# First turn's image statistics: batches of 12, 12 and 8, and three images read by ScalarE

## The chip, the cores and the metric

The kernel runs on one core of a Trainium2 chip. A core has five engines with queues of their own: TensorE (PE, matrix products), VectorE (DVE), ScalarE (ACT), GpSimdE (POOL) and SyncE (SP), which here issues every transfer; they meet only at semaphores. The metric is the device time of one execution in microseconds (us), as the median of several runs. One more execution is recorded by the hardware profiler; all rows below are of that one.

## The reference

x is 32 images of 1024 positions and 128 channels, in float32. Two residual layers are applied, each on a group normalization of its input (32 groups of 4 channels, mean and variance over all positions of an image):

```python
x = x + _L0_conv_ref(_gn(x), L0_conv_accumulators)
x = x + _L1_conv_ref(_gn(x), ...)

def _gn(v, G=32, eps=1e-05):
    g = v.reshape(B_, H_, W_, G, C_ // G)
    m = jnp.mean(g, axis=(1, 2, 4), keepdims=True)
    s = jnp.var(g, axis=(1, 2, 4), keepdims=True)
    return ((g - m) / jnp.sqrt(s + eps)).reshape(v.shape)
```

The first layer has weights of its own for each position: `log(exp(x - max) @ exp(log_w - max))` plus the maxima, with w normalized over its input channels. The second is an attention among the 1024 positions of each image, with a layer norm and a leaky ReLU behind it.

## The kernel before

X holds all images in SBUF, channels on the 128 partitions, 32 images of 1024 columns behind each other. Three stages follow on each other.

**First turn of statistics.** SyncE issues 16 loads of two images each (L272), then the first four of the 64 weight chunks of 1 MiB (L277, `Wt`, four slots). VectorE reads each image as it lands, in two pieces of 512 columns (`piece`, L688, BATCH_NORM_STATS2). A piece leaves six numbers per channel in `st`: for its even and its odd elements each a count, a mean and a sum of squared deviations. Images are closed in batches, here 16, 10 and 6 images (`BATCHES`, entries 0 to 2; entries 3 and 4 are the second turn's). To close a batch takes four steps, written by hand between pieces of later loads: `batch_sums` adds the means (L710), TensorE adds them over the four channels of a group (`sum_groups`, L1097); `batch_squares` takes the mean, the deviations of the parts' means, their squares and the sums (L716 to L731), and TensorE adds again; `batch_variances` makes the variance (L737), ACT the inverse root by Ln and Exp (`roots`, L451 and L453); `batch_scales` refines it and leaves each image's factor and offset in `RS` and `NB` (L746 to L754). The steps of batch 0 stand after loads 7, 8 and 9, those of batch 1 after loads 12, 13 and 14, those of batch 2 behind the last load. ACT runs in its queue, for each batch: the roots, a wait for the scales, and one exponential of 128 columns per image (`exps`, L457) into `ET[:, 0]`, the first 128 positions.

**First layer.** 64 chunks of 16 positions. For chunk c TensorE makes the sums of the weights (L1110), the products with the exponentials (L1120), and two chunks later the transposes (L1131). The first products wait for the exponentials of all 32 images. ACT makes four exponentials of the next 128 positions and the logarithm of a chunk (L465), GpSimdE a difference (L378), VectorE adds into X (L783), and from the 18th chunk on the second turn's statistics run beside. SyncE issues the load of chunk c + 4 when the products of chunk c are done, for the slot that they have left.

**Attention.** It begins when all chunks are in X and the first four images of the second turn are closed, and runs image by image, in the same way before and after.

Of the kernel before, what the change touches and what calls it, by code (L numbers as in the profile page):

```python
# [10 lines left out]
ACT = mybir.ActivationFunctionType  # L11
AX = mybir.AxisListType

P = 128
B = 32
NPOS = 1024
# [19 lines left out]
IPL = B // LOADS  # L36
PIECES = (2, 4)
NS = 12

BATCHES = ((0, 0, 16), (0, 16, 26), (0, 26, 32), (1, 0, 4), (1, 4, 32))  # L40


TT = NPOS // P
# [19 lines left out]
def build(nc, x, acc, adj_w, aff_w, aff_b, ln_g, ln_b, out, norm_rows, factor_rows):  # L63
    ctx = ExitStack()
    with ctx:
        def sem(name):
            return ctx.enter_context(nc.semaphore(name))

        def sb(name, shape, dt=F32, c=ctx):
            return c.enter_context(nc.sbuf_tensor(name, shape, dt))  # L70

        X = sb("X", [P, B, NPOS])
# [9 lines left out]
        gsum = sb("gsum", [P, B])  # L82
        RS = sb("RS", [P, B])
        NB = sb("NB", [P, B])
        flag = sb("flag", [1, 1], I32)

        l0 = ExitStack()

        st = sb("st", [P, B, PIECES[1], 6], c=l0)
# [14 lines left out]
        col = sb("col", [P, 1], c=tmp)  # L104
        dev = sb("dev", [P, B, PIECES[1], 2], c=tmp)
        tmp.close()
        ET = sb("ET", [P, 2, B, GP], c=l0)
# [50 lines left out]
        image_loaded = [sem(f"image_loaded{i}") for i in range(LOADS)]  # L158
        weights_loaded = [sem(f"weights_loaded{i}") for i in range(WS)]
        stat_pieces = sem("stat_pieces")  # L160
        away_read = sem("away_read")
        stat_steps = sem("stat_steps")
        stat_sums = sem("stat_sums")
# [80 lines left out]
        def place(b):  # L244
            return b if b < B - AWAY else b - (B - AWAY)
# [197 lines left out]
        def _(act):  # L443
# [4 lines left out]
            def roots(i):  # L448
                _, lo, hi = BATCHES[i]
                act.wait_ge(stat_steps, NS * i + 8)  # L450
                act.activation(yr[:, lo:hi], vv[:, lo:hi], ACT.Ln).then_inc(stat_roots, 1)  # L451
                act.wait_ge(stat_roots, 2 * i + 1)
                act.activation(yr[:, lo:hi], yr[:, lo:hi], ACT.Exp, scale=-0.5).then_inc(stat_roots, 1)  # L453

            def exps(g, images):
                for b in images:
                    act.activation(ET[:, g % 2, b, :], X[:, b, g * GP:(g + 1) * GP], ACT.Exp,  # L457
                                   bias=NB[:, b:b + 1], scale=RS[:, b:b + 1]).then_inc(exps_ready, 1)

            def logs(c):  # L460
# [3 lines left out]
                u = c % 2  # L464
                act.activation(LL[:, u, :, :], PS[:, 2 * u:2 * u + 2, :], ACT.Ln).then_inc(logs_ready, 1)  # L465


            act.wait_ge(flag_ready, 1)
            for i in range(3):
                roots(i)  # L470
                act.wait_ge(stat_steps, NS * (i + 1))
                exps(0, range(*BATCHES[i][1:]))
            per = B // GCH
            for c in range(NCH):
                g, i = divmod(c, GCH)
# [6 lines left out]
            def token_squares(b):  # L482
# [5 lines left out]
                else:  # L488
                    if b == BATCHES[3][2]:
                        act.wait_ge(stat_steps, 5 * NS)  # L490
                    act.wait_ge(nT_ready, b - 1)
                    act.wait_ge(values_made, 2 * (b - 1))
                if b == B - AWAY:
                    act.wait_ge(returned, 16 * AWAY)
                act.activation(ZT[b % 2], X[:, place(b), :], ACT.Square, bias=NB[:, b:b + 1], scale=RS[:, b:b + 1])\
                    .then_inc(sq_ready, 1)
# [175 lines left out]
        def _(dve):  # L672
# [13 lines left out]
            def piece(turn, m, b):  # L686
                w = NPOS // PIECES[turn]
                return dve.bn_stats(st[:, b, m, :], X[:, b, m * w:(m + 1) * w])  # L688

            def parts(i):  # L690
                turn, lo, hi = BATCHES[i]
                return st[:, lo:hi, 0:PIECES[turn], :].rearrange("p b m (e s) -> p b m e s", s=3)
# [3 lines left out]
            def deviation(i, away):  # L696
                turn, lo, hi = BATCHES[i]
                pieces = PIECES[turn]
                if away:
                    return room[4][:, 5 * QH:5 * QH + 8 * (hi - lo)].rearrange("p (b m e) -> p b m e", m=pieces, e=2)  # L700
                if turn:
                    return dev[:, lo:hi, :, :]
                return st[:, lo:hi, 2, 0:4].rearrange("p b (m e) -> p b m e", e=2)

            def batch_sums(i):
                _, lo, hi = BATCHES[i]
                dve.wait_ge(stat_pieces, i + 1)
                if i:
                    dve.wait_ge(stat_sums, 2 * i)
                dve.tensor_reduce(gsum[:, lo:hi], parts(i)[:, :, :, :, 1], AX.XY, ALU.add).then_inc(stat_steps, 1)  # L710

            def batch_squares(i, away=False):
                turn, lo, hi = BATCHES[i]
                pieces, at, d = PIECES[turn], NS * i, deviation(i, away)
                dve.wait_ge(stat_sums, 2 * i + 1)
                dve.tensor_scalar(mean[:, lo:hi], sums_of(i)[:, lo:hi], 1.0 / (2 * pieces * GC), None, ALU.mult)\  # L716
                    .then_inc(stat_steps, 1)
                if away:
                    dve.wait_ge(spilled[4], 16)
                    dve.wait_ge(away_read, 1)  # L720
                dve.wait_ge(stat_steps, at + 2)
                dve.tensor_tensor(d, parts(i)[:, :, :, :, 1],
                                  mean[:, lo:hi].unsqueeze(2).unsqueeze(3).broadcast_to([P, hi - lo, pieces, 2]),
                                  ALU.subtract).then_inc(stat_steps, 1)
                dve.wait_ge(stat_steps, at + 3)
                dve.tensor_tensor(d, d, d, ALU.mult).then_inc(stat_steps, 1)
                dve.wait_ge(stat_steps, at + 4)
                dve.tensor_reduce(gvar[:, lo:hi], d, AX.XY, ALU.add).then_inc(stat_steps, 1)
                dve.tensor_reduce(gsum[:, lo:hi], parts(i)[:, :, :, :, 2], AX.XY, ALU.add).then_inc(stat_steps, 1)
                dve.wait_ge(stat_steps, at + 6)  # L730
                dve.scalar_tensor_tensor(out=gsum[:, lo:hi], in0=gvar[:, lo:hi], scalar=float(NPOS // (2 * pieces)),  # L731
                                         in1=gsum[:, lo:hi], op0=ALU.mult, op1=ALU.add).then_inc(stat_steps, 1)

            def batch_variances(i):
                _, lo, hi = BATCHES[i]
                dve.wait_ge(stat_sums, 2 * i + 2)
                dve.tensor_scalar(vv[:, lo:hi], sums_of(i)[:, B + lo:B + hi], 1.0 / (NPOS * GC), GN_EPS, ALU.mult, ALU.add)\  # L737
                    .then_inc(stat_steps, 1)

            def batch_scales(i):  # L740
# [12 lines left out]
                dve.wait_ge(stat_steps, at + 11)  # L753
                dve.scalar_tensor_tensor(out=NB[:, lo:hi], in0=mean[:, lo:hi], scalar=-1.0, in1=RS[:, lo:hi],  # L754
                                         op0=ALU.mult, op1=ALU.mult).then_inc(stat_steps, 1)

            for i in range(LOADS):
                dve.wait_ge(image_loaded[i], 16)
                for b in range(i * IPL, (i + 1) * IPL):
                    for m in range(PIECES[0]):  # L760
                        done = piece(0, m, b)
                if (i + 1) * IPL in [hi for _, _, hi in BATCHES[0:3]]:
                    done.then_inc(stat_pieces, 1)

                for at, batch in ((7, 0), (12, 1)):
                    if i == at:
                        batch_sums(batch)
                    if i == at + 1:
                        batch_squares(batch)
                    if i == at + 2:  # L770
                        batch_variances(batch)
                        batch_scales(batch)
            batch_sums(2)
            batch_squares(2)
            batch_variances(2)
# [37 lines left out]
            def tokens(b):  # L813

                dve.wait_ge(n2_made, b + 1)
                dve.tensor_scalar(ZT[b % 2], X[:, place(b), :], RS[:, b:b + 1], NB[:, b:b + 1], ALU.mult, ALU.add)\
                    .then_inc(z_ready, 1)
# [172 lines left out]
            def general():  # L990
                with dve.Fori(0, B) as b:
# [3 lines left out]
                    def step(i):  # L995
                        dve.wait_ge(g_dve, d + i)

                    dve.tensor_scalar(ZB[:, :], xb, RS[:, bass.ds(b, 1)], NB[:, bass.ds(b, 1)], ALU.mult, ALU.add)\
                        .then_inc(g_dve, 1)
# [82 lines left out]
        def _(pe):  # L1082
# [11 lines left out]
            def sum_groups(i, h):  # L1094
                _, lo, hi = BATCHES[i]
                pe.wait_ge(stat_steps, NS * i + (1, 7)[h])
                pe.matmul(sums_of(i)[:, h * B + lo:h * B + hi], same_group[:, :], gsum[:, lo:hi], start=True, stop=True)\  # L1097
                    .then_inc(stat_sums, 1)
# [287 lines left out]
```

## Time and profile before

| | us |
|---|---|
| median of three runs | 1130.65 |
| lowest and highest | 1130.39, 1132.24 |
| profiled execution, its own time | 1132.57 |
| profiled execution, its span | 1130.8 |
| TensorE busy in the span | 1048.1 (93%) |
| ScalarE busy | 915.3 (81%) |
| VectorE busy | 829.1 (73%) |
| GpSimdE busy | 554.1 (49%) |

The busy shares are means over three stages with different limits, so they tell little on a change at the start; the views by stretches of time below do. The span runs from the first to the last instruction of the profiled execution. A time in a row counts from the start of that span.

### The profile page before, as it was taken

How to read it: one execution, taken by the hardware profiler on the slowest of the kernel's cores; microseconds unless marked ns; L12 is line 12 of the kernel's file. 1: busy time of each engine (PE TensorE's matmuls, PEld its weight loads, DVE VectorE, ACT ScalarE, POOL GpSimd, SP SyncE). 2: the span in 40 equal slices, each digit the busy share in tenths (PEclk: the TensorE clock that was granted, in tenths of full speed). 3: DMA queues.
4: the chain of work that ended last, by engine and by line, in shares of the span. 5: the costliest groups of instructions: out<-in, count | busy, mean ns of one | idle time of the engine just before them, and what ended most of it. 6: DMA issues, size and time to landing. Idle time of an engine off the chain costs nothing.

```text
span 1130.8 us, 20986 instructions
## 1 busy us (share of the span) xinstructions
PE 1048.1 (93%) x7392; PEld 792.4 (70%) x7392; DVE 829.1 (73%) x1577; ACT 915.3 (81%) x1806; POOL 554.1 (49%) x391
## 2 busy tenths in 40 slices
PE   0189999959999999999999999999999999999995
PEld 0155555547777777777777777777777777777773
DVE  7822555588777777777777788787777777777776
ACT  0499999537888888888888888888888888888885
POOL 0044455503455555555555555555555555555543
PEclk9999999969999999999999999999999999999998
DMA  8979999830122222224322222222222222222213
GB/s 356 391 307 377 416 409 396 336 131 20 66 76 82 79 76 76 76 77 144 131 82 76 76 76 77 79 90 81 87 78 79 82 76 75 76 83 78 75 57 95
DMA packets 46903, 158.15 MB, mean 140 GB/s; under 512 B 5848, under 2 KB 6732, under 8 KB 36556
## 3 DMA queue, kind: packets, MB, share of 16 engines
q1 hardware_dynamic: 46796, 156.78, 37.2%
q8 instruction: 61, 1.00, 0.4%
q14 instruction: 46, 0.38, 0.1%
HBM read 136.45 MB, written 20.31 MB: 139 GB/s over the span
## 4 chain that ended last, share of the span: by engine, by line
PE 85%; DVE 7%; DMA 5%; ACT 1%; issue 1%; POOL 1%; SPq 0%; POOLq 0%; DVEq 0%; ACTq 0%
PE PS L1143 23%; PE PS L1144 21%; PE PS L1145 21%; DMA Wt<-acc 5%; PE PS L1161 5%; PE PS L1120 4%; DVE st L688 4%; PE PS L1110 3%; PE PS L1155 3%; PE PS L1131 2%; PE PS L1149 2%; DVE Pl L856 0%; PE PS L1178 0%; POOL hl L397 0%; ACT ET L457 0%
## 5 line engine op out<-in xcount | busy, mean ns | idle before, releaser
L856 DVE TENSOR_TENSOR Pl<-PS,Ph 128x512 fp32r<-128x512 f32 x512 | 347.5, 689 | 109.9 <-ACT PS L533 104.6
L533 ACT ACTIVATE PS<-PS 128x512 f32<-128x512 f32 x512 | 302.4, 601 | 0.5 <-PE PS L1145 0.5
L532 ACT ACTIVATE Ph<-PS 128x512 fp32r<-128x512 f32 x384 | 229.3, 597 | 55.1 <-PE PS L1145 54.8
L1143 PE MATMUL PS<-Ph,hh 128*128 128x512 f32 x512 | 210.4, 411 | 0.8 <-DVE Pl L856 0.8
L1143 PE MATMUL PS<-uTh,nTh 128*128 128x512 f32 x512 | 200.7, 392 | 0.0
L1144 PE MATMUL PS<-Pl,hh 128*128 128x512 f32 x512 | 200.4, 391 | 0.0
L412 POOL TENSOR_TENSOR X<-X 128x512 f32<-128x512 f32 x62 | 79.4, 1281 | 246.5 <-DVE X L878 246.5
L1145 PE MATMUL PS<-Ph,hl 128*128 128x512 f32 x512 | 200.0, 391 | 0.0
L1144 PE MATMUL PS<-uTl,nTh 128*128 128x512 f32 x512 | 199.9, 391 | 0.0
L1145 PE MATMUL PS<-uTh,nTl 128*128 128x512 f32 x512 | 199.9, 390 | 0.0
L378 POOL TENSOR_TENSOR LL<-LL 128x512 f32<-128x512 f32 x64 | 82.6, 1291 | 141.8 <-ACT LL L465 141.8
L1143 PEld LDWEIGHTS PS<-Ph,hh 128*128 128x128 f32 x512 | 96.1, 188 | 44.9 <-issue 25.5
L404 POOL TENSOR_TENSOR X<-X 128x512 f32<-128x512 f32 x63 | 81.5, 1293 | 89.7 <-DMA NU<-factor_rows 89.7
L783 DVE TENSOR_TENSOR X<-PS,X 128x512 f32<-128x512 f32 x64 | 44.3, 692 | 97.1 <-PE PS L1131 97.1
L1143 PEld LDWEIGHTS PS<-uTh,nTh 128*128 128x128 f32 x512 | 96.2, 188 | 21.3
L1145 PEld LDWEIGHTS PS<-Ph,hl 128*128 128x128 f32 x512 | 96.1, 188 | 21.3
L1145 PEld LDWEIGHTS PS<-uTh,nTl 128*128 128x128 f32 x512 | 96.3, 188 | 21.1
L1144 PEld LDWEIGHTS PS<-uTl,nTh 128*128 128x128 f32 x512 | 96.2, 188 | 20.9
L1144 PEld LDWEIGHTS PS<-Pl,hh 128*128 128x128 f32 x512 | 96.4, 188 | 16.3
L457 ACT ACTIVATE ET<-X,NB,RS 128x128 f32<-128x128 f32 x256 | 104.4, 484 | 2.6 <-DVE NB L754 2.6
L397 POOL TENSOR_TENSOR hl<-X,hh 128x512 fp32r<-128x512 f32 x64 | 83.2, 1301 | 35.8 <-ACT hh L522 35.8
L561 ACT ACTIVATE X<-X,lbc,gcol 128x512 f32<-128x512 f32 x63 | 52.5, 833 | 58.9 <-POOL X L406 58.9
(126 smaller groups left out, 1708.6 us busy)
## 6 DMA issues: line engine op xcount, KB each, us to landing
Wt<-acc SPq DMA_DIRECT2D x64, 1024.0 KB, 7.5
X<-x SPq DMA_DIRECT2D x16, 1024.0 KB, 19.7
out<-X SPq DMA_DIRECT2D x64, 256.0 KB, 2.0
X<-factor_rows SPq DMA_DIRECT2D x63, 256.0 KB, 3.0
NU<-factor_rows SPq DMA_DIRECT2D x63, 256.0 KB, 3.5
SQ<-norm_rows SPq DMA_DIRECT2D x31, 512.0 KB, 3.6
out<-X SPq DMA_DIRECT2D x6, 512.0 KB, 4.7
X<-out SPq DMA_DIRECT2D x6, 512.0 KB, 6.4
```

The source lines that it names most:

```text
L378: pool.tensor_tensor(LL[:, c % 2, 0, :], LL[:, c % 2, 0, :], LL[:, c % 2, 1, :], ALU.subtract)\
L397: pool.tensor_tensor(hl[:, s, :, :].rearrange("p t c -> p (t c)"), hf[:, e, :], hh[:, s, :, :].rearrange("p t c -> p (t c)").bitcast(F32), ...
L404: pool.tensor_tensor(fac_of(n), out_of(n), fac_of(n), ALU.mult).then_inc(output_weighted, 1)
L412: pool.tensor_tensor(xv, xv, out_of(n), ALU.add).then_inc(residual_added, 1)
L457: act.activation(ET[:, g % 2, b, :], X[:, b, g * GP:(g + 1) * GP], ACT.Exp, bias=NB[:, b:b + 1], scale=RS[:, b:b + 1]).then_inc(exps_ready, 1)
L532: act.activation(Ph[:, g % RING, :], sl, ACT.Exp, scale=SHARP)
L533: act.activation(sl, sl, ACT.Exp, scale=SHARP).then_inc(weights_ready, 1)
L856: dve.tensor_tensor(Pl[:, r, :], SL[r], Ph[:, r, :].bitcast(F32), ALU.subtract)\
L1143: pe.matmul(out_, lh, rh, start=start, stop=False)
L1144: pe.matmul(out_, lh, rl, start=False, stop=False)
L1145: return pe.matmul(out_, ll, rh, start=False, stop=stop)
L1161: last = pe.matmul(w[:, t * C:(t + 1) * C], z[:, (e * HT + t) * C:(e * HT + t + 1) * C], Ac[:, :], start=True, stop=True)
```

## The change

The first turn is closed in batches of 12, 12 and 8 images. Batch 0 is closed after loads 5, 6 and 7, batch 1 after loads 11, 12 and 13, batch 2 at the end as before. VectorE no longer reads images 13, 17 and 25. ACT makes their entries of `st` in a new function `statistics`: a pass over the 1024 columns with the sum of all (accum_out), the negated mean, the mean written to the four parts of the two pieces, a pass with the squared deviations from the mean and their sum, and a quarter of that written to the four parts. Each step waits for the one before. The results of both passes themselves go to `ET[:, 1]`, which nobody reads. Image 13 stands ahead of the roots of batch 0 in ACT's queue, image 17 behind them, image 25 ahead of the roots of batch 1. VectorE's sums of batch 1 wait until images 13 and 17 are done, those of batch 2 until image 25 is.

```diff
-BATCHES = ((0, 0, 16), (0, 16, 26), (0, 26, 32), (1, 0, 4), (1, 4, 32))
+BATCHES = ((0, 0, 12), (0, 12, 24), (0, 24, 32), (1, 0, 4), (1, 4, 32))
+
+BY_ACT = (13, 17, 25)
+ACT_UPTO = (0, 2, 3)
...
+            def statistics(j):
+
+                b = BY_ACT[j]
+                total, mean_, square = [asum[:, 3 * j + i:3 * j + i + 1] for i in range(3)]
+                slots = st[:, b, 0:PIECES[0], :].rearrange("p m (e s) -> p m e s", s=3)
+                dump = ET[:, 1, 0:8, :].rearrange("p b n -> p (b n)")
...
+                act.wait_ge(image_loaded[b // IPL], 16)
+                if j:
+                    act.wait_ge(act_steps, 5 * j)
+                act.activation(dump, X[:, b, :], ACT.Identity, accum_out=total).then_inc(act_steps, 1)
+                act.wait_ge(act_steps, 5 * j + 1)
+                act.activation(mean_, total, ACT.Copy, scale=-1.0 / NPOS).then_inc(act_steps, 1)
+                act.activation(slots[:, :, :, 1], spread(total), ACT.Copy, scale=1.0 / NPOS).then_inc(act_steps, 1)
+                act.wait_ge(act_steps, 5 * j + 3)
+                act.activation(dump, X[:, b, :], ACT.Square, bias=mean_, accum_out=square).then_inc(act_steps, 1)
+                act.wait_ge(act_steps, 5 * j + 4)
+                act.activation(slots[:, :, :, 2], spread(square), ACT.Copy, scale=1.0 / (2 * PIECES[0]))\
+                    .then_inc(act_steps, 1)
...
             for i in range(3):
+                if i == 0:
+                    statistics(0)
+                if i == 1:
+                    statistics(2)
                 roots(i)
+                if i == 0:
+                    statistics(1)
                 act.wait_ge(stat_steps, NS * (i + 1))
                 exps(0, range(*BATCHES[i][1:]))
...
                 dve.wait_ge(stat_pieces, i + 1)
+                if i in (1, 2):
+
+                    dve.wait_ge(act_steps, 5 * ACT_UPTO[i])
...
-                    for m in range(PIECES[0]):
-                        done = piece(0, m, b)
+                    if b not in BY_ACT:
+                        for m in range(PIECES[0]):
+                            done = piece(0, m, b)
...
-                for at, batch in ((7, 0), (12, 1)):
+                for at, batch in ((5, 0), (11, 1)):
```

ScalarE's queue from the start to the exponentials of the second batch, before. ET is the tile of exponentials, yr the roots, vv the variances, NB and RS offsets and factors; the semaphores it waits for stand in brackets:

```order
L446 ACTIVATE squares,col<-PS 128x128 [waits setup_products]
L451 ACTIVATE yr<-vv 128x16 [waits stat_steps,flag_ready]
L453 ACTIVATE yr<-yr 128x16 [waits stat_roots]
L457 ACTIVATE ET<-X,NB,RS 128x128 [waits stat_steps]
L457 ACTIVATE ET<-X,NB,RS 128x128 x15
L451 ACTIVATE yr<-vv 128x10 [waits stat_steps]
L453 ACTIVATE yr<-yr 128x10 [waits stat_roots]
L457 ACTIVATE ET<-X,NB,RS 128x128 [waits stat_steps]
L457 ACTIVATE ET<-X,NB,RS 128x128 x9
```

The same queue with the change, from the roots of batch 0 to those of batch 1 (asum holds the sums of `statistics`; the lines are those of the changed file, where L456 is `roots` and L462 `exps`):

```order
L456 ACTIVATE yr<-vv 128x12 [waits stat_steps]
L458 ACTIVATE yr<-yr 128x12 [waits stat_roots]
L485 ACTIVATE ET,asum<-X 128x1024 [waits act_steps,image_loaded8]
...
L492 ACTIVATE st<-asum 128x4 [waits act_steps]
L462 ACTIVATE ET<-X,NB,RS 128x128 [waits stat_steps]
L462 ACTIVATE ET<-X,NB,RS 128x128 x11
L485 ACTIVATE ET,asum<-X 128x1024 [waits act_steps,image_loaded12]
L487 ACTIVATE asum<-asum 128x1 [waits act_steps]
L488 ACTIVATE st<-asum 128x4
L490 ACTIVATE ET,asum<-X,asum 128x1024 [waits act_steps]
L492 ACTIVATE st<-asum 128x4 [waits act_steps]
L456 ACTIVATE yr<-vv 128x12 [waits stat_steps]
```

Between roots and exponentials, and again between exponentials and the next roots, stand five instructions that wait for an image. VectorE's queue around the closing of batch 0, before (gsum and gvar are sums, vv the variance; BN_STATS is a piece):

```order
L688 BN_STATS st<-X 128x6 x32
L710 TENSOR_REDUCE gsum<-st 128x16
L688 BN_STATS st<-X 128x6 x4
L716 TENSOR_SCALAR mean<-PS 128x16
L722 TENSOR_TENSOR st<-st,mean 128x16x4
L726 TENSOR_TENSOR st<-st 128x16x4
```

And with the change (L722 is the piece, L747 the sums, L753 the mean):

```order
L722 BN_STATS st<-X 128x6 [waits image_loaded5]
L722 BN_STATS st<-X 128x6 x3
L747 TENSOR_REDUCE gsum<-st 128x12 [waits stat_pieces]
L722 BN_STATS st<-X 128x6 [waits image_loaded6]
L722 BN_STATS st<-X 128x6
L753 TENSOR_SCALAR mean<-PS 128x12 [waits stat_sums]
```

The sums come after 24 pieces instead of 32, and two pieces, those of image 12, stand between them and the squares (from the mean on) instead of four.

## Rows read from the trace of the kernel before

**Rows 1.** The page: the chain's shares by engine, and the DMA engines' busy tenths in 40 slices.

```profile
DMA  8979999830122222224322222222222222222213
...
PE 85%; DVE 7%; DMA 5%; ACT 1%; issue 1%; POOL 1%; SPq 0%; POOLq 0%; DVEq 0%; ACTq 0%
```

**Rows 2.** The chain of waits, 0 to 66 us: start, length, what ended last.

```profile
8.69 14.31 DVE st L688 x24
...
23.01 2.47 DVE st L688 x4
...
28.25 2.38 DVE st L688 x4
...
31.83 2.38 DVE st L688 x4
...
35.69 7.14 DVE st L688 x12
...
43.05 2.38 DVE st L688 x4
...
46.52 2.38 DVE st L688 x4
...
50.19 2.48 DVE st L688 x4
...
56.82 2.42 ACT ET L457 x6
...
59.29 1.94 PE PS L1120 x32
```

**Rows 3.** Loads of x (load 6; 10 to 12; 15): issue times, then time to landing.

```profile
L272 SPq DMA_DIRECT2D X<-x x1: 440/440/440, 6.3 to 6.3; - x1
...
DMA to landing us min/median/max: 16.7/16.7/16.7
...
L272 SPq DMA_DIRECT2D X<-x x3: 445/486/4923, 8.4 to 9.4; - x3
...
DMA to landing us min/median/max: 24.6/27.1/29.1
...
L272 SPq DMA_DIRECT2D X<-x x1: 2114/2114/2114, 18.7 to 18.7; - x1
...
DMA to landing us min/median/max: 27.3/27.3/27.3
```

**Rows 4.** ScalarE in order of time, 0 to 160 us: start, length, group, idle before it.

```profile
35.72 6.26 ACT L457 ACTIVATE ET<-X,NB,RS 128x128 f32<-128x128 f32 x16 [0.87 <-DVE NB L754]
49.01 0.21 ACT L451 ACTIVATE yr<-vv 128x10 f32<-128x10 f32 x1 [7.03 <-DVE vv L737]
...
50.31 3.96 ACT L457 ACTIVATE ET<-X,NB,RS 128x128 f32<-128x128 f32 x10 [0.85 <-DVE NB L754]
```

**Rows 5.** ScalarE in order of time: an accumulator reading, and passes over 1024 columns.

```profile
8.00 0.19 ACT L446 ACTIVATION_READ_ACCUMULATOR squares<-PS 128x1 f32 x1
...
235.26 1.24 ACT L495 ACTIVATE ZB<-X,NB,RS 128x1024 f32<-128x1024 f32 x1 [0.82 <-DVE NB L754]
...
258.80 1.06 ACT L510 ACTIVATE nTh<-SQ 128x1024 fp32r<-128x1024 f32 x1
```

**Rows 6.** TensorE: products by line, 55 to 62.4 us; in order of time; 229 to 249 us.

```profile
L1120 PE MATMUL PS<-Wt,ET x36: 272/419/430, 59.3 to 62.3; 128*32 128x128 f32 x36
...
59.29 1.94 PE L1120 MATMUL PS<-Wt,ET 128*32 128x128 f32 x32 [2.12 <-ACT ET L457]
...
229.00:249.00 20.00, 10.51 (x40) 7.03 (x41) 17.75 (x52) 6.20 (x11) 0.00 (x0) 0.50 0.40 159
```

**Rows 7.** Stretches: length, busy PE, PEld, DVE, ACT, POOL, PEclk, DMA share, GB/s; weight issues.

```profile
55.00:59.00 4.00, 2.17 (x10) 0.42 (x10) 0.83 (x5) 2.59 (x8) 0.00 (x0) 1.00 0.01 2
...
130.00:200.00 70.00, 68.06 (x1195) 39.48 (x1188) 36.37 (x81) 67.09 (x136) 34.88 (x27) 1.00 1.00 405
...
L277 SPq DMA_DIRECT2D Wt<-acc x60: 327/328/328, 61.3 to 215.4; - x60
```

More of the change, by code:

```diff
@@ L84, in build @@
         NB = sb("NB", [P, B])
+        asum = sb("asum", [P, 3 * len(BY_ACT)])
         flag = sb("flag", [1, 1], I32)
@@ L160, in build @@
         stat_pieces = sem("stat_pieces")
+        act_steps = sem("act_steps")
         away_read = sem("away_read")
@@ L465, in logs, with spread @@
                 act.activation(LL[:, u, :, :], PS[:, 2 * u:2 * u + 2, :], ACT.Ln).then_inc(logs_ready, 1)
+            def statistics(j):
[3 more added lines that the diff above has]
+                dump = ET[:, 1, 0:8, :].rearrange("p b n -> p (b n)")
+                def spread(col):
+                    return col.unsqueeze(2).broadcast_to([P, PIECES[0], 2])
+                act.wait_ge(image_loaded[b // IPL], 16)
[10 more added lines that the diff above has]
+                    .then_inc(act_steps, 1)
             act.wait_ge(flag_ready, 1)
             for i in range(3):
+                if i == 0:
+                    statistics(0)
+                if i == 1:
+                    statistics(2)
                 roots(i)
+                if i == 0:
+                    statistics(1)
                 act.wait_ge(stat_steps, NS * (i + 1))
```

## The prediction

> **What bounds the kernel now.** I read the page first. Its chain is 85% TensorE and 7% VectorE, and its DMA row is full for eight slices of 28 us and thin after them [rows 1]. So there are three stages: statistics of x with VectorE as the bound, the first layer with the weight stream as the bound, and the attention with TensorE as the bound. The diff touches the first stage alone, so the chain of the first 66 us comes next [rows 2]. The reader is to see one engine in it: VectorE reads image after image (L688, two pieces of 512 columns each; four pieces, one load of two images, take 2.38 us, so one piece takes 0.595 us) from 8.69 us until 52.67 us. Then the last batch of six images is closed, which ends at 56.82 us, ACT writes six exponentials (56.82 to 59.24), and at 59.29 TensorE starts the first products.
>
> There is a second limit just beneath. The landing times of the loads of x [rows 3] are issue plus time to landing: load 6 at 6.3 + 16.7 = 23.0 us, load 10 at 33.0, load 11 at 8.9 + 27.1 = 36.0, load 12 at 38.5, load 15 at 18.7 + 27.3 = 46.0. Loads come every 2.5 us, VectorE needs 2.38 us for one, so in its first eight loads it is as fast as memory: the pieces of load 6 start at 23.01, the moment it lands, and take 2.47 instead of 2.38 us [rows 2]. It falls behind only by what closing batches costs, and by the end it is 4.2 us late (load 15 is read from 50.19, and landed at 46.0). What is taken from VectorE can thus win at most about those 4.2 us.
>
> What follows moves with the first products: SyncE issues the fifth weight chunk when they are done, at 61.3 us, the DMA engines stand from 55 to 59 us (share 0.01), and afterwards they are busy all the time (1.00 from 130 to 200 us) [rows 7]. The stage is one stream of 60 chunks that begins when the first products end, so I take a shift of that moment as a shift of the end.
>
> **The change part by part.**
> *Six pieces leave VectorE.* Images 13, 17 and 25 cost it 6 x 0.595 = 3.57 us.
>
> *Batches of 12, 12 and 8.* The same three closings remain, with 12 columns in place of 16 and 10. From the gaps in the chain [rows 2], a closing beside pieces costs VectorE, for 16 images, 0.27 (sums, to 28.25) + 1.20 (squares, 30.63 to 31.83) + 1.48 (variances and scales, 34.21 to 35.69) = 2.95 us, and for 10 images 0.22 + 1.09 + 1.29 = 2.60 us. For 12 I take 0.23 + 1.12 + 1.32 = 2.67 us. Against 2.95 + 2.60 the two give 5.34, 0.2 us less. The last closing costs 56.82 - 52.67 = 4.15 us for six images; for eight I add 0.05.
>
> *The new course of VectorE.* The first twelve images (24 pieces) end at 23.00 as now. Sums: 23.23. Image 12 alone: 24.42. Squares: 25.54. Load 7 (landed 25.5): 27.92. Variances, the roots and scales: 29.24. Image 16 alone: 30.43. Load 9: 32.81. Load 10 lands at 33.0: 35.38. Load 11 lands at 36.0, so VectorE stands 0.6 us: 38.38. Sums: 38.61. Image 24: 39.80. Squares: 40.92. Load 13 (at 41.0 by the pace of the loads): 43.4. Variances and scales: 44.7. Load 14: 47.1. Load 15: 49.5 with the 0.1 us that the last group also shows at 50.19. So the last piece ends at 49.55 instead of 52.67: 3.1 us won. The 3.57 + 0.2 on paper is cut by the two short stands for loads 10 and 11.
>
> *Tail.* 49.55 + 4.20 = 53.75 for the last scales. ACT then has eight exponentials instead of six, at 3.96 / 10 = 0.39 us each [rows 4], so 0.78 us of the gain goes back. First products at 53.75 + 2.47 + 0.78 = 57.0 against 59.29. **Sum: 3.1 - 0.05 - 0.78 = 2.3 us.** If VectorE weren't held for load 11 it would be 2.9; if the scales step costs 1.48 as for 16 images, in both batches (only the second lies behind load 11), 2.1.
>
> *ACT's new work.* One image is two passes over 1024 columns, one reading of the accumulator behind each, and three instructions of one or four columns. The trace has a Square over 1024 columns at 1.24 us and a Copy over 1024 at 1.06, and an accumulator reading at 0.19 us [rows 5]; small instructions of ACT take 0.21 [rows 4]. Lower bound: 1.06 + 1.24 + 3 x 0.21 = 2.9, if the readings hide. Upper: 2 x 1.24 + 2 x 0.19 + 3 x 0.21 + 4 waits of 0.05 = 3.7. I take 3.4, between the two. Is it hidden? Image 13 lands at 23.0, done at 26.4; the first roots behind it are wanted at 28.0. Image 17 starts behind those roots at 28.5 and is done at 31.9; the second sums want it at 38.4. Twelve exponentials run from there to 36.6. Image 25 lands at 38.5, done at 41.9; the roots behind it are wanted at 43.4. So the smallest cover is 1.5 us, and the price is nothing. Now ACT stands in those places: it waits 7.03 us before the second roots at 49.01 [rows 4]. The new waits of VectorE on ACT's steps end long before VectorE comes to them. The exponentials of the second batch (12 x 0.39 = 4.7 from 44.7) end at 49.4, and the last roots are wanted at 52.6. That ACT reads X beside VectorE costs nothing: twelve pieces beside sixteen exponentials take 7.14 / 12 = 0.595 each, as they do alone, 14.31 / 24 [rows 2, 4].
>
> *TensorE's clock.* The granted clock of the profile stands at full around the start of the products (1.00 from 55 to 59 us, [rows 7]), yet half of their first matmuls take 419 ns or more, and the shortest 272 [rows 6]: the first set, 1.94 us of it, ran at the low one of TensorE's two levels (1.2 and 2.4 GHz), and the second, from 62.3 us, at the high one. Ahead of them TensorE had stood for 2.12 us [rows 6], between the sums of the first chunk and the products. With the change this stand grows by the two exponentials to about 2.9 us, and all starts 2.3 us earlier. I take the cost of the low level as unchanged. Bounds: a rise that doesn't move with the work comes 2.3 us later in it, and half of that, 1.15 us, is lost; an earlier one wins about as much, since the low stretch lasts at most 3 us from 59.3. The same holds at the turn between the stages, where from 229 to 249 us the granted clock is 0.50 while TensorE is busy half the time [rows 6].
>
> The Trainium skill, TensorE: Matmul & The Clock Gate (Part 1), says that the chip's look at TensorE's activity runs freely and isn't started by the kernel, so that the same kernel ends its slow matmuls earlier or later from run to run. By that, the later rise is a thing of single runs, not of the change, and the sum stays at 2.3; a rise tied to the launch would leave 1.2.
>
> **The rivals.**
> *A, the clock rises later in the work*: 2.3 - 1.15 = 1.2 us, 1129.5. For it: a longer stand ahead of the products. Against: the stretch before them (sums of the first chunk) is as long as before. The mirror image, an earlier rise, gives 1127.2.
> *B, the gain is swallowed by the weight stream*: its time isn't fixed. from the first of the 60 issues at 61.3 to the last at 215.4 are 59 steps of 2.61 us [rows 7], while the loads of x need 2.5; if it loses 2 us by chance of memory the result is 1130.3. For: its rate is 405 GB/s in 130 to 200 us [rows 7], and nothing says why. Against: it starts earlier, at the same state of its four slots.
> *C, slower*: ACT becomes the bound of the statistics. Let S be the time of one image. The first group ends at 23.0 + S; from S = 5.0 on the roots wait for it and end at 23.5 + S; the second group ends at 23.5 + 2S, the twelve exponentials at 28.2 + 2S, the third group at 28.2 + 3S, and the roots that VectorE wants at 43.4 are late by 3S - 15.2. The gain is gone at S = 5.8, and the result is slower by over 0.2% from S = 6.6 (the 2.3 lost and 2.3 more: 1132.9 and above). The rows give 2.9 to 3.7, so it takes twice the price, as by a pass with accumulation at half speed or a table load at each change of function. The one table load of the kernel and the mix of Square, Copy and Ln speak against it.
> *D, it doesn't do what it says*: VectorE's pieces would be fewer but its end the same if the loads of x landed later than in this execution. Each 1 us later costs 1 us of the gain from load 11 on; it runs into A and B.
>
> **How the numbers follow.** The profiled execution took 1132.57 us with a span of 1130.8, and the three runs' median is 1130.65, 1.9 below it. Its forecast is 1132.57 - 2.3 = 1130.3; the median's, 1130.65 - 2.3 = **1128.3**. About 0.2% is what a measurement of this kernel tells from no change, and 0.2% below is 1128.4: the forecast sits on the bound. Chances: the sum as it stands, within 0.6 us, 0.60; A 0.16, its mirror 0.08; B and D 0.10; C 0.06. Faster by over 0.2%: somewhat over half of the first, and the mirror, 0.45. Within: 0.49. Slower: 0.06. The range leaves out C and the far end of B: 1126.9 to 1130.6, which takes in the 1.9 us by which the runs of before differ.
>
> **What would show it.** VectorE's pieces end at 49.5 (right) or near 52 (wrong). A stand of VectorE of 0.4 to 0.8 us for load 11 near 35.4. ACT's group on one image 2.9 to 3.7 us, its second roots following the variances within 0.2 us; a VectorE stand of over 0.7 us ahead of its scales, ended by ACT, is C. Eight exponentials from 53.8, the first products at 57.0 +- 0.3. The first weight issue behind them at 59.0 and the last at 213.1; if the last is later by less than 1.8 us against before, B. Matmuls of the products at the low level for some 3 us from the first (moved with the work) or for 5 us (A). The prediction is wrong if the first products start after 58 us, or if they start at 57 and the end doesn't follow.

## The result, and the profile after

| | before | with the change |
|---|---|---|
| median, 22 runs each | 1130.73 us | 1127.61 us |
| lowest and highest | 1127.73, 1135.80 | 1125.73, 1132.08 |
| profiled execution, its time | 1132.57 | 1127.59 |
| its span | 1130.8 | 1125.9 |

The ratio is 0.9977, with a 95% interval of 0.9966 to 0.9987: 2.6 us faster, between 1.5 and 3.8 (the two medians in the table lie 3.1 us apart, inside that interval). The forecast was 2.3 us less and 1128.3 us; the measured median lies 0.7 us below it, inside the range. The gain is clear of zero, but not of the 0.2% bound on which the forecast sat: the interval reaches from 0.13% to 0.34%. In the 22 runs of each kernel the spread (8.1 and 6.4 us) is two to three times the gain, and the two profiled executions differ by 4.9 us of span, twice the gain. So the profile says where things stand, and the many runs what they are worth.

The chain of waits of the changed kernel, 0 to 66 us (start, length, what ended last; answers to [rows 2]):

```profile
8.23 25.26 DMA X<-x
33.49 0.02 issue
33.51 2.47 DVE st L722 x4
...
38.51 0.22 DVE gsum L747
38.73 1.19 DVE st L722 x2
...
41.05 2.39 DVE st L722 x4
...
49.59 0.02 issue
...
53.81 3.19 ACT ET L462 x8
57.00 0.04 issue
57.05 1.94 PE PS L1158 x32
58.98 1.71 PE PS L1148 x8
60.69 1.34 PE PS L1158 x32
```

VectorE's last piece ends at 49.59 us (foretold 49.55, before 52.67), and the first products start at 57.05 (57.0, before 59.29). Up to 33.49 us the chain is now the transfer of x and no longer VectorE. VectorE in order of time (start, length, group, idle before it) shows the closings and the one stand:

```profile
8.61 14.32 DVE L722 BATCH_NORM_STATS2 st<-X 128x6 f32<-128x512 f32 x24
22.97 0.21 DVE L747 TENSOR_REDUCE gsum<-st 128x12 f32<-128x48 f32 x1
23.10 1.27 DVE L722 BATCH_NORM_STATS2 st<-X 128x6 f32<-128x512 f32 x2
24.29 0.15 DVE L753 TENSOR_SCALAR mean<-PS 128x12 f32<-128x12 f32 x1
...
25.42 2.47 DVE L722 BATCH_NORM_STATS2 st<-X 128x6 f32<-128x512 f32 x4
27.80 0.15 DVE L774 TENSOR_SCALAR vv<-PS 128x12 f32<-128x12 f32 x1
28.48 0.17 DVE L783 SCALAR_TENSOR_TENSOR gvar<-vv,yr 128x12 f32<-128x12 f32 x1 [0.52 <-ACT yr L458]
...
29.18 3.69 DVE L722 BATCH_NORM_STATS2 st<-X 128x6 f32<-128x512 f32 x6
33.51 4.96 DVE L722 BATCH_NORM_STATS2 st<-X 128x6 f32<-128x512 f32 x8 [0.65 <-DMA X<-x]
...
44.74 4.84 DVE L722 BATCH_NORM_STATS2 st<-X 128x6 f32<-128x512 f32 x8
```

The squares take 25.42 - 24.29 = 1.13 us (taken: 1.12), variances and scales 29.18 - 27.80 = 1.38 (1.32), and VectorE stands 0.65 us for load 10 and some 0.1 for load 11 (the eight pieces of the two take 4.96 us, the eight at 44.74 take 4.84), against 0.8 for both in my sum. The wait of 0.52 us ahead of the scales is that of before (0.59 to 0.51 us): the roots come no later. ScalarE in order of time shows the price of one image, here 13, and how long ScalarE stands behind it:

```profile
22.97 1.06 ACT L485 ACTIVATE ET<-X 128x1024 f32<-128x1024 f32 x1 [14.79 <-DMA X<-x]
23.93 0.19 ACT L485 ACTIVATION_READ_ACCUMULATOR ET<-X 128x1 f32 x1
24.15 0.20 ACT L487 ACTIVATE asum<-asum 128x1 f32<-128x1 f32 x1
24.26 0.19 ACT L488 ACTIVATE st<-asum 128x4 f32<-128x4 f32 x1
24.48 1.15 ACT L490 ACTIVATE ET<-X,asum 128x1024 f32<-128x1024 f32 x1
25.54 0.19 ACT L490 ACTIVATION_READ_ACCUMULATOR ET<-X,asum 128x1 f32 x1
25.75 0.21 ACT L492 ACTIVATE st<-asum 128x4 f32<-128x4 f32 x1
27.99 0.21 ACT L456 ACTIVATE yr<-vv 128x12 f32<-128x12 f32 x1 [2.02 <-DVE vv L774]
...
43.54 0.21 ACT L456 ACTIVATE yr<-vv 128x12 f32<-128x12 f32 x1 [2.06 <-DVE vv L774]
```

From 22.97 to 25.96 it is 3.0 us, where I took 3.4 between 2.9 and 3.7, and 2.0 us of cover are left ahead of both roots.

Of the 4.9 us between the two spans, only 2.2 lie ahead of the products. The first spill (SyncE's first transfer to `out`, issued when all chunks are in X) cuts what follows in two: the stretch from the first products to the first spill, which is the first layer, and the rest to the end. Before, and with the change, SyncE in order of time:

```profile
229.14 5.37 SPq L281 DMA_DIRECT2D out<-X  x6
```

```profile
224.44 5.36 SPq L286 DMA_DIRECT2D out<-X  x6
```

The stretch from the first products to the first spill took 229.14 - 59.29 = 169.9 us before and 224.44 - 57.05 = 167.4 after, and the rest 901.7 and 901.5 us. That 2.5 us in the weight stream was not in my sum. The issues of the 60 chunks say the same, before in [rows 7], after:

```profile
L282 SPq DMA_DIRECT2D Wt<-acc x60: 322/328/328, 59.1 to 210.6; - x60
```

151.5 us from first to last instead of 154.1. Whether it belongs to the change is the first question for the experiments.

### The profile page after: what moved, and what is told of

The parts are those of the page before. It is cut to its first block, busy times and chain, and to the rows that moved or that the text cites. A ratio compares the mean times of both kernels' runs of the same rounds, so it can differ in the third digit from the quotient of the medians.

```text
span 1125.9 us, 21003 instructions
## 1 busy us (share of the span) xinstructions
PE 1046.5 (93%) x7392; PEld 791.2 (70%) x7392; DVE 826.0 (73%) x1571; ACT 923.6 (82%) x1827; POOL 553.8 (49%) x391
## 4 chain that ended last, share of the span: by engine, by line
PE 85%; DMA 6%; DVE 5%; ACT 2%; issue 1%; POOL 1%; SPq 1%; POOLq 0%; DVEq 0%; ACTq 0%
PE PS L1181 22%; PE PS L1182 21%; PE PS L1183 21%; PE PS L1199 5%; PE PS L1158 5%; PE PS L1148 4%; DMA Wt<-acc 4%; PE PS L1193 3%; PE PS L1169 2%; DMA X<-x 2%; PE PS L1187 2%; DVE st L722 2%; DVE Pl L894 0%; SPq L277 0%; PE PS L1216 0%
## 5 line engine op out<-in xcount | busy, mean ns | idle before, releaser
L566 ACT ACTIVATE Ph<-PS 128x512 fp32r<-128x512 f32 x384 | 229.2, 597 | 53.7 <-PE PS L1183 53.5
L462 ACT ACTIVATE ET<-X,NB,RS 128x128 f32<-128x128 f32 x256 | 104.4, 483 | 1.7 <-DVE NB L791 1.7
```

Source lines behind the costliest of these rows:

```text
L566: act.activation(Ph[:, g % RING, :], sl, ACT.Exp, scale=SHARP)
```

## The experiments

Theory: VectorE's chain and the last batch's exponentials set the first products, and their shift is the end's shift. Rivals: one of the two parts is enough; the stream's shorter stretch belongs to the change (one way: the new tile moves the weight slots by 64 bytes); the stream makes good what starts late; ScalarE is or becomes the bound; the low clock level at the start costs time.

All profiles in one table, in us: start of the first products, issue of the first spill, the stretch between them, the rest to the end of the span; then the ratio to the kernel before. The stretch is the difference of the two columns ahead of it, and the rest is the span less the spill. The kernels were measured in groups, each group on another chip and against runs of the kernel before on the same chip: batches_only, images_only, pad_only and after_again; act_slow, late_start, image_29 and pe_busy; before_again, pe_busy4 and image_29_busy4. So ratios compare across groups better than medians do. In pe_busy the last of the added matmuls ran among the first products.

| kernel | products | spill | stretch | rest | ratio (95%) |
|---|---|---|---|---|---|
| before | 59.29 | 229.14 | 169.9 | 901.7 | |
| before_again | 59.27 | 227.44 | 168.2 | 901.6 | 1.0003 (0.9988 to 1.0018) |
| the change | 57.05 | 224.44 | 167.4 | 901.5 | 0.9977 (0.9966 to 0.9987) |
| after_again | 57.01 | 223.94 | 166.9 | 901.3 | 0.9973 (0.9957 to 0.9989) |
| batches_only | 59.77 | 227.68 | 167.9 | 901.9 | 0.9999 (0.9983 to 1.0015) |
| images_only | 57.32 | 224.95 | 167.6 | 901.5 | 0.9978 (0.9961 to 0.9995) |
| pad_only | 59.09 | 227.11 | 168.0 | 901.7 | 0.9992 (0.9974 to 1.0010) |
| act_slow | 59.91 | 226.67 | 166.8 | 902.3 | 0.9993 (0.9978 to 1.0008) |
| late_start | 61.64 | 228.79 | 167.2 | 902.1 | 1.0015 (1.0000 to 1.0029) |
| image_29 | 56.17 | 223.55 | 167.4 | 902.2 | 0.9973 (0.9959 to 0.9987) |
| pe_busy | 57.92 | 223.04 | 165.1 | 902.0 | 0.9984 (0.9972 to 0.9996) |
| pe_busy4 | 57.03 | 226.16 | 169.1 | 901.7 | 0.9960 (0.9943 to 0.9978) |
| image_29_busy4 | 55.85 | 222.26 | 166.4 | 901.4 | 0.9959 (0.9945 to 0.9973) |

**The batches alone.**

```diff
-BATCHES = ((0, 0, 16), (0, 16, 26), (0, 26, 32), (1, 0, 4), (1, 4, 32))
+BATCHES = ((0, 0, 12), (0, 12, 24), (0, 24, 32), (1, 0, 4), (1, 4, 32))
...
-                for at, batch in ((7, 0), (12, 1)):
+                for at, batch in ((5, 0), (11, 1)):
```

> The kernel before with batches of 12, 12 and 8 alone; VectorE reads all 32 images. My theory (VectorE's chain of the first turn, then the exponentials of the last batch, set the first products, and they set the end): six pieces come back, so the last piece ends near 52.2 us, the scales at 56.4, eight exponentials follow, first products near 59.6 us, 0.4 later than before (59.29); time 1130.7 to 1131.1, ratio 1.000. Rival (the new batches alone give the gain, since they close nearer to the loads' pace): first products near 57 us, ratio 0.998.

First products at 59.77 us, ratio 0.9999. The new batches alone win nothing: VectorE's last piece ends 0.3 us earlier, two more exponentials cost 0.8, and the products come 0.5 us later.

**The images alone.**

```diff
-BY_ACT = (13, 17, 25)
-ACT_UPTO = (0, 2, 3)
+BY_ACT = (13, 17, 19)
+ACT_UPTO = (1, 3, 3)
...
-                if i in (1, 2):
+                if i in (0, 1):
```

with the old `BATCHES` and places of closing, and image 17 ahead of the first roots, 19 behind them.

> Batches of 16, 10 and 6 as before, three images read by ACT (13, 17 and 19, since 25 would come too late for batch 1; 13 and 17 ahead of the first roots, 19 behind them). My theory: VectorE waits for loads 10, 11 and 12 in turn, its last piece ends near 50.7 us, six exponentials follow, first products near 57.3 us, 2.0 earlier than before; ratio 0.998. So the images alone carry nearly all of the gain and the batches only move where it is lost. Rival (both parts are needed): first products at 58 us or later.

57.32 us and 0.9978. VectorE in order of time ahead of the last closing:

```profile
48.21 2.46 DVE L721 BATCH_NORM_STATS2 st<-X 128x6 f32<-128x512 f32 x4
50.71 0.18 DVE L746 TENSOR_REDUCE gsum<-st 128x6 f32<-128x24 f32 x1
```

Its last piece ends at 50.7, 1.1 us later than with the new batches, and two exponentials fewer give 0.8 back. With images that ScalarE can take in time, the images carry the gain, and the batches are worth 0.3 us of it in the traces; the ratios (0.9978 and 0.9977) don't tell the two apart. Image 25 as in the change was not tried with the old batches: there it belongs to batch 1, which closes right behind the load that brings it.

**The place of the weight slots.** The kernel before with one line more:

```diff
+        asum = sb("asum", [P, 9])
         flag = sb("flag", [1, 1], I32)
```

> The kernel before with the new small tile asum allocated and never used: all tiles behind it, the weight slots among them, move by 64 bytes in SBUF, and nothing else changes. In the one profile of the changed kernel the stretch from the first products to the first spill was 167.4 us against 169.9 before, 2.5 us shorter, which my sum didn't have. Theory N (chance of the weight stream in that execution): here again anything from 166 to 170 us, first products at 59.3, ratio 1.000. Theory P (the place of the weight slots matters): near 167.4 us, and a ratio near 0.998 with the first products still at 59.3.

**The change and the kernel before once more.**

> The changed kernel once more, for a second split of its time into three parts. First products at 57.05 us again, as no step of that stage depends on chance by my theory; then the stretch to the first spill, 167.4 us if the shorter stream is the change's doing, 168 to 170 if it was chance; and 901.5 us from the first spill to the end, as in both profiles so far. Ratio 0.998.

> The kernel before once more, unchanged. In its first profile the stretch from the first products to the first spill took 169.85 us; in eight profiles of variants it took 166.8 to 168.0. Theory N (169.85 was the stream's chance in one execution): 167 to 168.5 us here, first products at 59.3, ratio 1.000. Theory P (the kernel before has a slower stream than every variant): 169.5 us or more again.

The expectation of before_again names eight profiles of variants between 166.8 and 168.0 us; pe_busy, on record by then with 165.1, is not among them. The stretch is 168.0 us with the slots moved and 168.2 us without; in the first profile of the kernel before it was 169.9. Over the thirteen profiles here it runs from 165.1 to 169.9, and another profile of the same program gives another value by 1.7 us (before) and 0.5 (the change). So 1.7 of the 2.5 us between the first two profiles come back within the kernel before, unchanged (the execution, or the chip, differs), and the place of the weight slots isn't what shortened the stretch. That about 1 us belongs to the change is not excluded. The four profiles in which VectorE reads every image have 167.9, 168.0, 168.2 and 169.9 us; of the nine in which ScalarE reads some, eight have 165.1 to 167.6 and one, pe_busy4, 169.1. The medians of the two sets are 0.9 us apart, and the ratios lean the same way: 2.6 and 3.1 us of gain for the change in two measurements, where the products start 2.2 us earlier. What would cause it, no run here shows. What repeats is the start of the products: 59.29 and 59.27 (59.09 with the slots moved), 57.05 and 57.01.

**A late start.** Eight pieces more on VectorE's chain:

```diff
+            for n in range(8):
+                dve.bn_stats(waste[:, 6 * n:6 * n + 6], X[:, 31, 0:512])
             batch_sums(2)
```

> The changed kernel with eight more pieces of VectorE (into a tile that nobody reads) between its last piece and the last batch's sums: 8 x 0.595 = 4.8 us more on the chain. Tests whether a shift of the first products is a shift of the end. My theory: first products at 61.8 us, the stretch from them to the first spill unchanged within the spread of the stream (167 to 170 us), the end 4.8 us later than the changed kernel, ratio to before 1.002. Rival (the weight stream makes good what starts later, as all four slots are full by then): stretch shorter by 2 us or more, ratio 1.000 or below.

```profile
61.64 1.94 PE L1161 MATMUL PS<-Wt,ET 128*32 128x128 f32 x32 [2.90 <-ACT ET L463]
```

First products at 61.64, 4.6 us after the change's, stretch 167.2, as with the change (167.4 and 166.9). Its ratio lies 0.0038 above the change's, which is 4.3 us. The stream makes nothing good that these measurements could show, to about 2 us; a shift of the first products is a shift of the end. This is the step on which the whole sum stands.

**A slow ScalarE.**

```diff
+                for n in range(3):
+                    act.activation(dump, X[:, b, :], ACT.Copy).then_inc(more, 1)
+                    act.wait_ge(more, 3 * j + n + 1)
                 act.activation(dump, X[:, b, :], ACT.Identity, accum_out=total).then_inc(act_steps, 1)
```

> The changed kernel with three more passes (Copy over the image's 1024 columns) ahead of each of ACT's three groups, so that one image takes S = 2.95 + 3 x 1.06 = 6.1 us instead of 2.95. Tests the point from which ACT becomes the bound, which I put at S = 5.0 to 5.3. My theory: the first roots come 1.1 us late, the third group ends near 46.5 us, 2.9 us behind the moment at which VectorE wants the second roots, VectorE stands there, and the first products come at 60.0 us, 2.9 later than 57.05; the end moves by the same 2.9. Rival (the waits of VectorE have slack enough, since it waits for loads anyway): first products by 58 us.

VectorE in order of time, the scales of batches 0 and 1:

```profile
29.64 0.17 DVE L787 SCALAR_TENSOR_TENSOR gvar<-vv,yr 128x12 f32<-128x12 f32 x1 [1.68 <-ACT yr L459]
...
46.89 0.17 DVE L787 SCALAR_TENSOR_TENSOR gvar<-vv,yr 128x12 f32<-128x12 f32 x1 [3.13 <-ACT yr L459]
```

Against the 0.52 us that these waits have anyway, the first roots are 1.2 and the second 2.6 us late, and the first products come at 59.91, 2.9 later than with the change, as foretold (60.0). At twice its price per image ScalarE is the bound and takes back the gain in the trace. The median of this run, 1129.20, is 1.6 us above the change's and its stretch the third shortest; its ratio, 0.9993 (0.9978 to 1.0008), tells it neither from the kernel before nor, surely, from the change. So the loss is shown in the trace up to the products, not in the time.

**TensorE busy ahead of the products.** First with five matmuls that all write the same quarter of the output rows:

```diff
+                if c == 0:
+                    for _ in range(5):
+                        pe.matmul(W1[0:32, :], ones[:, :], Wt[:, 0, 0:CJ, :].rearrange("k i s -> k (i s)"),
+                                  start=True, stop=True)
```

> The changed kernel with five more matmuls on TensorE (results that nobody reads) between the sums of the first chunk and the first products, where it stands for 2.9 us; at the low level they take 5 x 0.48 = 2.4 us. In the changed kernel's profile the first two sets of products ran at the low level (1.94 and 1.34 us, as against 1.04). Theory K (the low level costs time that the stream doesn't make good): the clock rises before or in the first set, the first two sets take about 1.0 each, the second chunk's load is issued 2 us earlier against the first products, and the end comes 1 to 2 us earlier, ratio to before 0.996 to 0.997. Rival (the stream is the bound, the start of TensorE is covered by the four full slots): sets get shorter, the stretch to the first spill stays 167 to 170, ratio 0.998.

TensorE in order of time, then two of its weight loads (each of these matmuls has two records, and a weight load for each; L1148 are the sums of the first chunk, L1156 the added ones, L1162 the products):

```profile
52.15 1.94 PE L1148 MATMUL PS<-Wt,ones 128*32 128x512 f32 x8
53.86 4.64 PE L1156 MATMUL PS<-Wt,ones 128*32 128x512 f32 x9
57.92 0.45 PE L1162 MATMUL PS<-Wt,ET 128*32 128x128 f32 x6
...
60.34 1.09 PE L1162 MATMUL PS<-Wt,ET 128*32 128x128 f32 x31
```

```profile
54.71 0.18 PEld L1156 LDWEIGHTS PS<-Wt,ones 128*32 128x32 f32 x1 [0.68 <-issue]
55.34 0.11 PEld L1156 LDWEIGHTS PS<-Wt,ones 128*32 128x32 f32 x1 [0.45 <-issue]
```

The five took some 5 us (nine of the ten records took 4.64) and not 2.4, and held the products by 0.9 us. But they did bring the clock up ahead of the products. The added records start 0.85 us apart until 54.7 us and 0.43 us apart from 55.3, the weight loads shrink from 0.18 to 0.11 us, and the products take 272 to 328 ns each, where with the change the first set takes 417 to 432. This is the one profile in which both first sets run at the high level. The first weight issue came no sooner for it, 1.97 us behind the first product (2.0 with the change), as the last added matmul ran among the products; the second set took 1.1 us instead of 1.56. The ratio is 0.9984 (0.9972 to 0.9996). By the start of the products alone, 1.37 us ahead of before, it would be 0.9988; by theory K, with 0.9 us of delay added, 0.997 to 0.998, at the lower end of the interval. So it leans against a price of 1 to 2 us for the low level and doesn't settle it. The matmuls were then built anew with four, one to each quarter:

```diff
+                if c == 0:
+                    for q in range(Q):
+                        pe.matmul(W1[32 * q:32 * q + 32, :], ones[:, :],
+                                  Wt[:, 0, q * CJ:(q + 1) * CJ, :].rearrange("k i s -> k (i s)"),
+                                  start=True, stop=True)
```

> The changed kernel with four more matmuls (results that nobody reads) behind the sums of the first chunk, this time one to each quarter of the output rows as those sums have it, so that they take 1.94 us at the low level and end near 56.1, ahead of the products at 57.05. In the run with five to one quarter they ran one behind the other for 4.6 us and held the products. Theory K (time at the low level is passed on to the end): the first set at 57.05 takes about 1.0 us instead of 1.94, the first weight issue comes at 58.1 instead of 59.1, and the stretch from the first products to the first spill is 1 us shorter, 166 to 167 us; ratio 0.996 to 0.997. Rival (the stream makes it good): the first issue comes earlier, but the stretch stays at 167 to 168 us; ratio 0.9975.

TensorE in order of time:

```profile
53.90 1.93 PE L1156 MATMUL PS<-Wt,ones 128*32 128x512 f32 x8
57.03 1.94 PE L1163 MATMUL PS<-Wt,ET 128*32 128x128 f32 x32 [1.19 <-ACT ET L462]
...
60.45 1.58 PE L1163 MATMUL PS<-Wt,ET 128*32 128x128 f32 x32
```

The stand shrank from 2.9 to 1.19 us and yet the first set ran at the low level and the second mostly too, as in the changed kernel. So the run didn't do what it was to do in the profiled execution, and its stretch, 169.1 us, is the second longest. Its ratio, 0.9960, overlaps the change's interval, so it doesn't show that the matmuls do anything. The start of its products alone would give 0.9980, just outside its interval (0.9943 to 0.9978): one place where the time is better than the sum, and no run says why. What bears on the clock further are the other profiles, below.

**A fourth image, and both.**

```diff
-BY_ACT = (13, 17, 25)
-ACT_UPTO = (0, 2, 3)
+BY_ACT = (13, 17, 25, 29)
+ACT_UPTO = (0, 2, 4)
...
                 if i == 0:
                     statistics(1)
+                if i == 1:
+                    statistics(3)
```

> The changed kernel with a fourth image, 29, read by ACT behind the second roots (one that lands at 43.5 us). My theory: VectorE's last piece ends at 48.4 us, which is the landing of the last load (46.0) and four pieces, 1.2 earlier than 49.6, the floor of this stage; ACT's exponentials of batch 1 end near 51.7 and hold the last roots by 0.4 us at most; first products at 55.9 to 56.2 us, ratio to before 0.997. Rival (ACT has become the bound): the last roots come as late as before, first products at 57.0.

> Both: image 29 by ACT, and the four matmuls. My theory: first products at 56.2 us, at the high level, so the first weight issue near 57.2; the end 0.9 us ahead of the changed kernel by the first and up to 1 us more by the second, ratio to before 0.996. Rival: nothing beyond image_29 alone, ratio 0.997.

VectorE, then ScalarE in order of time in image_29:

```profile
45.00 3.69 DVE L724 BATCH_NORM_STATS2 st<-X 128x6 f32<-128x512 f32 x6
48.72 0.19 DVE L749 TENSOR_REDUCE gsum<-st 128x8 f32<-128x32 f32 x1
...
47.05 4.71 ACT L462 ACTIVATE ET<-X,NB,RS 128x128 f32<-128x128 f32 x12
51.67 0.19 ACT L456 ACTIVATE yr<-vv 128x8 f32<-128x8 f32 x1
```

The last piece ends at 48.7 and the products start at 56.17, 0.9 us ahead of the change; in image_29_busy4, 55.85. The last roots follow the exponentials without a stand, so a fifth image would likely hold them; no run tried it. The medians are 1127.41 and 1126.07 us. Both versions beat the kernel before. The second has the lowest median and ratio of all (0.9959), but its interval reaches 0.9973 and the change's begins at 0.9966, so it isn't shown to beat the change. Both kernels with the four matmuls have a lower ratio than their counterparts without, by 0.0017 and 0.0014, and in image_29_busy4 the second set did run at the high level (1.05 us); with these intervals that is a hint and no more.

## Why the prediction was right, and where it was not

*The chain of the first turn.* Every sum of it holds within 0.1 us but one, the end of load 10 (see the next point): last piece 49.59 for 49.55, scales 53.78 for 53.75, products 57.05 for 57.0. The closings, the price of a piece and the 0.78 us of two more exponentials came from [rows 2 and 4] and stand.

*The floor beneath.* That the loads of x would cut the 3.8 us on paper to 3.1 was right, and the load that sets it too: load 11 landed at 36.0 us (8.8 + 27.2), as in the sum. The place of the stand was wrong. I had VectorE stand 0.2 us for load 10 and 0.6 for load 11. It stood 0.65 us for load 10, which landed at 33.5 instead of 33.0, and 0.1 for load 11, so the sign that I named (0.4 to 0.8 us for load 11 near 35.4) didn't show. Since load 11 holds VectorE in either case, the half microsecond that the landing of load 10 was off cost the sum nothing. Taking the landing of load 10 from the kernel before was the step that failed: it is 33.0 and 32.9 us in the two profiles of the kernel before, and 33.5 in both of the change. Whether the change moves it was not looked into by a run.

*ScalarE's work costs nothing.* Right: 3.0 us per image, 2.0 us of cover left. The point from which it would cost was placed by the formula 3S - 15.2. With S = 6.16 us (the first group of act_slow, 23.00 to 29.16) it gives 3.3 us; VectorE waited 2.6 longer, and the products came 2.9 later. Rival C had the right mechanism, which was far off here.

*Shift of the products, shift of the end.* Shown by late_start (4.6 us later, 4.3 us by the ratios) and in line with the table as a whole: the ratios follow the products' start from 0.9959 at 55.85 to 1.0015 at 61.64. Row by row they scatter by some 0.1%, and pe_busy4 lies 0.2% below what its start says. That the gain comes out at 2.6 us and not 2.2, and the median 0.7 us below the forecast, is scatter or the open part of the stretch.

*The stream.* I gave its chance one rival (B) and only on the side that swallows the gain, by 2 us. Between the two profiles it went 2.5 us the other way, which is why the profiled execution fell to 1127.59 where I had 1130.3, and why the last weight issue is at 210.6 and not 213.1. The profile of before was at the long end: a second one had its last issue at 213.2 instead of 215.4.

*The clock.* I bounded a later rise at half of 2.3 us. In the changed kernel's profile this came about: the second set still ran mostly at the low level (1.34 us in the chain, 1.56 in order of time), while before it ran at the high one, as [rows 6] let one see by the shortest matmul. The low level lasted some 4 us from the first product, between my 3 for a rise that moves with the work and 5 for one that doesn't. The price did not show. In before_again both first sets ran at the low level, 1.94 us each, and its stretch is 1.7 us shorter than that of the first profile, with one:

```profile
59.27 1.94 PE L1120 MATMUL PS<-Wt,ET 128*32 128x128 f32 x32 [2.12 <-ACT ET L457]
...
62.69 1.94 PE L1120 MATMUL PS<-Wt,ET 128*32 128x128 f32 x32
```

In act_slow too the second set was slow (1.92 us), and its stretch is the third shortest, 166.8 us; pe_busy, with both sets at the high level, has the shortest, 165.1. So a price of 1.15 us, if there is one at all, is below what these profiles can show against 4.7 us of spread in the stream; rival A's size rests on nothing that was measured. The Trainium skill, TensorE: Matmul & The Clock Gate (Part 1), has the end of the slow matmuls vary from run to run of one kernel; by that, the two profiles of the kernel before may differ in it, and they do.

At the turn to the attention the record is clearer. The granted clock was 0.50 for 20.5 us before (229.2 to 249.6) and for 13.6 us with the change (225.4 to 239.0), where the spill comes 4.7 us earlier. From 240 to 250 us, before and after (columns as in [rows 7]):

```profile
240.00:250.00 10.00, 8.16 (x23) 6.39 (x24) 8.98 (x19) 2.60 (x6) 0.00 (x0) 0.52 0.00 0
```

```profile
240.00:250.00 10.00, 8.34 (x43) 7.04 (x44) 7.13 (x13) 5.77 (x12) 1.29 (x2) 1.00 0.17 53
```

From the first spill to the end the two take 901.7 and 901.5 us. In before_again the low level lasted 17.1 us, with a rest of 901.6, and the rest of all profiles lies between 901.3 and 902.3. So 7 us more or less at the low level there cost no more than a few tenths.

*The chances.* I held "within 0.2%" slightly likelier (0.49) than faster (0.45), with the forecast on the bound, and it came out at 0.23%, with an interval on both sides of the bound.

**Open:** whether the stretch has a part, of about 1 us, that belongs to the change; what makes the weight stream take 165 to 170 us; whether the low level costs anything there, and so whether matmuls ahead of the products do anything.

## What to carry to other kernels

When work is moved from a bound engine to one that stands, write out the course of both instruction by instruction against the landing times of the data. Here that gave the shift of the next stage to 0.1 us, where the plain sum of what was removed would have been off by 0.7. Then prove by a deliberate delay that the shift reaches the end. And take two profiles of the kernel before: a part of the span that differs between them by as much as the gain can't be read from one pair.

## What had not been expected of the hardware

Small matmuls (128 rows deep, 512 columns, 32 output rows) that all write the same 32 output rows run one behind the other: in pe_busy their records start 0.85 us apart at the low level and 0.43 at the high one, with two records to a matmul, so 1.7 and 0.86 us for each. Four of them, each with output rows of its own, took 1.93 us together at the low level (pe_busy4), hardly more than one alone. And neither the low level in TensorE's first two sets of products, nor 7 us of it at the turn to the attention, showed as a cost in stages that wait for something else.
